# A new order of side jobs on three engines of a state-space scan, and two state products in separate column groups

## The diff under test

The lists of ScalarE, TensorE and VectorE are put into another order. `exps(1)` is cut so that its first four exponentials stand ahead of `z_silu`; `seed(2)` goes ahead of `dbc_copy` and of six exponentials; `xnT_scale` goes ahead of `set_next_diag` and `softplus_in`; the copies of `xb` go ahead of the second half of `exps(2)`; the exponentials of the next chunk's first tile start after one `ut_copy` and not after two. On TensorE the projections of x move from units 6 and 7 to 5 and 6, `x_proj`, `dt_proj` and `x_transpose` to earlier units, the output projection to a later one, and `n_sum` of tiles 2, 3 and 0 stands amid its unit and not behind it. The PSUM ring's table `JOBS_IN` follows. On VectorE `softplus_sum` comes a unit earlier and `residual` two later. The product for the middle state gets a column of its own in `tri`, so that it takes all 128 rows where it took 64.

```diff
--- before.py
+++ after.py
@@ -47,7 +47,7 @@
 SPAN = P // 2
 TIME_ROW, MID_ROW = 32, 96
 KU = TIME_ROW + BT
-EDGE = HT + 1
+EDGE = HT + 2
 HN = 8
 NU = ET * NB
 DBC = 96
@@ -99,7 +99,7 @@
     return divmod(u, NB)
 
 
-JOBS_IN = {"z": 0, "xp": 2, "dt": 3, "xt": 5, "x": 6, "conv": 8, "u": 10}
+JOBS_IN = {"z": 0, "xp": 2, "xt": 3, "dt": 4, "x": 6, "conv": 8, "u": 10}
 FRONT_0 = {"xt": 0, "x": 1, "conv": 3, "xp": 5, "dt": 6, "u": 8}
 FRONT_1 = {"xt": 12, "x": 13, "conv": 15}
 FRONT = 17
@@ -112,7 +112,7 @@
     if k == 1 and kind in FRONT_1:
         return FRONT_1[kind] + i
     m = k - {"z": 0, "xp": 1, "dt": 1, "u": 1, "xt": 2, "x": 2, "conv": 2}[kind]
-    gone = 5 if m == GC - 2 and kind == "u" or m == GC - 1 else 0
+    gone = 5 if m == GC - 2 and kind == "u" or m == GC - 1 else 1 if m == GC - 2 and kind == "dt" else 0
     return FRONT + JOBS * m + JOBS_IN[kind] + i - gone
 
 
@@ -608,41 +608,43 @@
                 square(2, 2)
                 x_norm(2, 2)
 
-            items = [("own", z_silu(0)),
+            items = [("own", exps(1, 0, 4)),
+                     ("own", z_silu(0)),
                      ("own", z_silu(1)),
                      ("front", xc_silu),
                      ("own", exp_ln),
-                     ("own", exps(1, 0, 10)),
+                     ("own", exps(1, 4, 10)),
+                     ("back", seed(2)),
                      ("front", dbc_copy),
                      ("own", exps(1, 10, N)),
-                     ("back", seed(2)),
+                     ("pre", xnT_scale),
                      ("own", set_next_diag),
                      ("front", softplus_in),
-                     ("pre", xnT_scale),
                      ("own", exps(2, 0, 8)),
                      ("front", softplus_ln),
                      ("back", seed(3)),
-                     ("own", exps(2, 8, N)),
                      ("pre", halo_front),
                      ("pre", xb_copy(0)),
+                     ("own", exps(2, 8, N)),
                      ("pre", xb_copy(1)),
                      ("pre", halo_keep),
                      ("own", keep_xc),
-                     ("own", exps(3, 0, 4)),
+                     ("own", exps(3, 0, 8)),
                      ("pre", conv_out(0)),
                      ("own", seed(0)),
-                     ("own", exps(3, 4, N)),
+                     ("own", exps(3, 8, N)),
                      ("pre", conv_out(1)),
                      ("front", ut_copy(0)),
+                     ("front", exps(0, 0, 4)),
                      ("front", ut_copy(1)),
-                     ("front", exps(0, 0, 4)),
+                     ("front", exps(0, 4, 8)),
                      ("front", ut_copy(2)),
                      ("own", seed(1)),
-                     ("front", exps(0, 4, 8)),
+                     ("front", exps(0, 8, 12)),
                      ("front", ut_copy(3)),
-                     ("front", exps(0, 8, 12)),
+                     ("front", exps(0, 12, 14)),
                      ("front", mid_copy),
-                     ("front", exps(0, 12, N)),
+                     ("front", exps(0, 14, N)),
                      ("far", square),
                      ("far", x_norm)]
 
@@ -792,8 +794,8 @@
                         mm = pe.matmul(flat[slot][0:N, :], mv[from_q][from_b][:, :, HT],
                                        ut[from_q][from_b][:], start=True, stop=True)
                         if b:
-                            mm = pe.matmul(flat[slot][MID_ROW:MID_ROW + N, :], mv[q][b - 1][0:SPAN, :, HT - 1],
-                                           ut[q][b - 1][0:SPAN, :], start=True, stop=True)
+                            mm = pe.matmul(flat[slot][MID_ROW:MID_ROW + N, :], mv[q][b - 1][:, :, HT + 1],
+                                           ut[q][b - 1][:], start=True, stop=True)
                     mm.then_inc(s["proj_done"], 1)
                 return f
 
@@ -880,36 +882,36 @@
 
             amid = [(0, "own", z_part(0, 0)),
                     (1, "own", z_part(1, 0)),
-                    (2, "late", out_proj(0, 0)),
-                    (3, "front", x_proj(0)),
-                    (6, "pre", x_part(0, 0)),
-                    (7, "pre", x_part(1, 0)),
-                    (8, "pre", conv(1, 0)),
+                    (2, "front", x_proj(0)),
+                    (3, "late", out_proj(0, 0)),
+                    (4, "back", n_sum(2)),
+                    (5, "pre", x_part(0, 0)),
+                    (6, "pre", x_part(1, 0)),
+                    (7, "pre", conv(0, 0)),
+                    (8, "back", n_sum(3)),
                     (9, "pre", conv(2, 0)),
-                    (10, "pre", conv(3, 0))]
+                    (10, "pre", conv(3, 0)),
+                    (12, "own", n_sum(0))]
 
             items = [(0, "own", z_part(0, 1)),
                      (0, "back", n_sum(1)),
                      (1, "own", z_part(1, 1)),
-                     (2, "late", out_proj(0, 1)),
-                     (2, "late", out_proj(1, 0)),
-                     (2, "late", out_proj(1, 1)),
-                     (3, "front", x_proj(1)),
-                     (4, "back", n_sum(2)),
-                     (4, "front", dt_proj),
-                     (5, "pre", x_transpose),
-                     (6, "pre", x_part(0, 1)),
-                     (7, "pre", x_part(1, 1)),
-                     (7, "pre", conv(0, 0)),
+                     (2, "front", x_proj(1)),
+                     (2, "pre", x_transpose),
+                     (3, "late", out_proj(0, 1)),
+                     (3, "front", dt_proj),
+                     (4, "late", out_proj(1, 0)),
+                     (4, "late", out_proj(1, 1)),
+                     (5, "pre", x_part(0, 1)),
+                     (6, "pre", x_part(1, 1)),
                      (7, "pre", conv(0, 1)),
+                     (8, "pre", conv(1, 0)),
                      (8, "pre", conv(1, 1)),
-                     (8, "back", n_sum(3)),
                      (9, "pre", conv(2, 1)),
                      (9, "front", b_transpose),
                      (10, "pre", conv(3, 1)),
                      (11, "front", u_block(0)),
                      (12, "front", u_block(1)),
-                     (12, "own", n_sum(0)),
                      (13, "front", u_block(2)),
                      (14, "front", u_block(3)),
                      (15, "front", mid_state)]
@@ -1072,9 +1074,9 @@
 
             items = [(1, "back", gate(1)),
                      (3, "own", zero_carry),
-                     (4, "late", residual),
                      (5, "back", gate(2)),
-                     (6, "front", softplus_sum),
+                     (5, "front", softplus_sum),
+                     (6, "late", residual),
                      (7, "front", correction),
                      (8, "front", step_size),
                      (9, "back", gate(3)),
@@ -1723,6 +1725,8 @@
         tri[carry:carry + N, 0:HT] = BETA ** (steps + 1.0)
         tri[time:time + HT, 0:HT] = within
     tri[0:N, HT] = BETA ** float(BT)
+    tri[0:N, HT + 1] = BETA ** float(HT)
+    tri[TIME_ROW:SPAN, HT + 1] = within[:, HT - 1]
     tri[TIME_ROW:KU, HT] = -BETA ** (BT - 1.0 - np.arange(BT))
     again = np.ones((P, NX, TT), np.float32)
     again[:, :, 0] = 0.0
```

## What the kernel has to compute

```python
def _block(x, ...):
    xb, z = split(x @ in_w.T)
    xb = silu(causal_conv(xb, 4 taps) + cb)
    delta, Bm, Cm = split(xb @ xp_w.T)
    delta = softplus(delta @ dtw.T + dtb)
    dA = exp(delta[..., None] * -exp(a_log))
    mi = delta[..., None] * Bm[:, :, None, :] * xb[..., None]
    for t in steps:                       # h, v: 512 x 16
        v = BETA * v + mi[t]              # BETA = 0.6
        h = dA[t] * h + v
        y[t] = sum_n(h * Cm[t])
    return ((y + dp * xb) * silu(z)) @ ow.T

for i in range(2):
    x = x + _block(rmsnorm(x), ...)
x = layernorm(x0 + x)
x = layernorm(x + experts(x))
```

## Where the time went without the edit

| what | value |
|---|---|
| time, median of three runs | 2770.91 us |
| profiled execution, its time | 2785.01 us |
| profiled execution, its span | 2782.9 us |
| mean granted TensorE clock | 0.879 of full |
| TensorE matmul busy | 2403.8 us, 86% |
| TensorE weight load busy | 1326.9 us, 48% |
| VectorE busy | 1899.4 us, 68% |
| ScalarE busy | 1772.1 us, 64% |
| GpSimd busy | 1979.1 us, 71% |

### Its profile

The page is one execution under the profiler, slowest core; times in us unless marked ns, Lnnn a source line. Parts: engine busy times, 40 slices in busy tenths (PEclk is TensorE's granted clock), DMA queues, the critical chain, the costliest instruction groups (busy, mean ns, idle before and its releaser), DMA issues. The chain is left out here.

```text
span 2782.9 us, 35571 instructions
## 1 busy us (share of the span) xinstructions
PE 2403.8 (86%) x10344; PEld 1326.9 (48%) x10344; DVE 1899.4 (68%) x3026; ACT 1772.1 (64%) x3962; POOL 1979.1 (71%) x1039
## 2 busy tenths in 40 slices
PE   6989989899999999989989899999999884529994
PEld 3444444444444444444444444444444433516662
DVE  1777777777777777767767777777777894563222
ACT  5777767777777777767767777777777761302213
POOL 0688877887877887777777788887877893016773
PEclk8999999999999999989989999999999976559997
DMA  4588778888888888878878878888878898404546
GB/s 133 92 147 143 136 138 145 150 147 145 146 145 145 146 148 160 153 138 155 148 142 144 148 137 148 146 147 146 148 143 146 149 163 187 167 15 88 99 102 151
DMA packets 294127, 388.04 MB, mean 139 GB/s; under 512 B 16800, under 2 KB 206496, under 8 KB 293984
## 3 DMA queue, kind: packets, MB, share of 16 engines
q0 software_dynamic: 215120, 255.89, 60.5%
q1 hardware_dynamic: 77344, 130.65, 13.7%
q10 hardware_dynamic: 1584, 0.54, 0.1%
HBM read 122.26 MB, written 34.08 MB: 56 GB/s over the span
## 5 line engine op out<-in xcount | busy, mean ns | idle before, releaser
L1123 POOL TENSOR_TENSOR da<-da,cb 128x1024 f32<-128x1024 f32 x512 | 1425.6, 2784 | 417.6 <-DVE first L1027 255.7
L1022 DVE TENSOR_TENSOR_SCAN da<-da,pv 128x512 f32<-128x512 f32 x1024 | 1194.0, 1208 | 17.7
L577 ACT ACTIVATE da<-dl,rate 128x256 f32<-128x256 f32 x2048 | 851.0, 497 | 173.2 <-PE pY L841 167.0
L813 PE MATMUL pv<-mv,ut 64*128 64x256 f32 x4096 | 792.3, 467 | 29.2 <-DVE da L1022 13.1
L813 PEld LDWEIGHTS pv<-mv,ut 64*128 64x128 f32 x4096 | 338.8, 202 | 479.3 <-issue 271.2
L1016 DVE TENSOR_TENSOR pv<-pv,first 128x16 f32<-128x16 f32 x512 | 91.6, 179 | 374.0 <-PE pv L813 365.3
L687 PE MATMUL pp<-xnT,w_in 128*128 128x256 f32 x1024 | 327.3, 448 | 21.4 <-ACT xnT L453 21.4
L718 PE MATMUL pp<-xb,wdiag 128*128 128x256 f32 x1024 | 284.0, 407 | 37.2 <-ACT xb L461 36.9
L841 PE MATMUL pY<-da,ident 128*128 128x256 f32 x512 | 163.4, 448 | 125.1 <-ACT pY L414 75.1
L687 PEld LDWEIGHTS pp<-xnT,w_in 128*128 128x128 f32 x1024 | 197.1, 214 | 143.2 <-issue 80.7
L718 PEld LDWEIGHTS pp<-xb,wdiag 128*128 128x128 f32 x1024 | 181.2, 193 | 127.0 <-issue 62.4
(11 more groups left out here) (163 smaller groups left out, 2683.5 us busy)
## 6 DMA issues: line engine op xcount, KB each, us to landing
da<-da POOLq DMA_DIRECT2D x128, 1024.0 KB, 8.8
cb<-c_rows SPq DMA_DIRECT2D x128, 512.0 KB, 5.9
da<-da POOLq DMA_DIRECT2D x128, 512.0 KB, 5.5
da<-da POOLq DMA_DIRECT2D x128, 256.0 KB, 8.2
xo<-seq SPq DMA_DIRECT2D x32, 256.0 KB, 6.8
seq<-xo SPq DMA_DIRECT2D x32, 256.0 KB, 2.2
w<-in_w SPq DMA_DIRECT2D x16, 512.0 KB, 5.8
x_in<-seq SPq DMA_DIRECT2D x31, 256.0 KB, 5.9
```

What stands on the lines that cost most here:

```text
L577: ins_ = act.activation(da[et][:, :, n, :], dl[q][:, et, :].rearrange("p (b t) -> p b t", b=NB), ACT.Exp, scale=rate[c // NC][:, et, n:n + 1])
L813: return pe.matmul(pv[u % 2][:, to, k * HT:(k + 1) * HT], ut[q][b][rows, et * P:(et + 1) * P], mv[q][b][rows, to, 0:HT], start=True, stop= ...
L1022: dve.tensor_tensor_scan(a[:, to], a[:, to], v[:, to], 0.0, ALU.mult, ALU.add).then_inc(s["scan_done"], 1)
L1123: pool.tensor_tensor(h, h, cb[:, b, :], ALU.mult).then_inc(s["p_done"], 1)
```

## Forecast, written ahead of the run

No engine is full; in-order TensorE, stopping for side jobs that wait for ScalarE, mostly ends last in a chunk. Of 6.3 plus 2.7 us a chunk about 3.5 stays, 110 us over 31 chunks: 2660 us, range 2585 to 2735.

## Timing with the edit

Change in run time: -3.3%.

The kernel after takes 2679.71 us (median of four runs, 2675.22 to 2684.61), the kernel before 2770.46 us in the same comparison. The ratio is 0.967, with a 95% interval of 0.9648 to 0.9692: 91 us or 3.3% faster.

What follows compares the result with a forecast made beforehand.

Steps and rivals of the forecast that it cites:

- 5.5 us a chunk aside for losses: Over a scan chunk, somewhat over half of the 9.0 us won is given back and about 3.5 us kept.
- the sums in mid-unit: On TensorE, sums now ahead of VectorE's half product can meet a reduction DMA not landed; unfavourable case some 2 us, three times a chunk.
- The overlap itself: Third, carried and middle state products, all of 128 rows in different columns, overlap on TensorE: about 0.9 us from each of three blocks.
- There VectorE is rarely the one that waits: At the state products, the 2.7 us a chunk from overlap comes where VectorE seldom waits, so not all counts.
- Parts taken as a sum: Per scan chunk, 6.3 us from two removed TensorE stops and 2.7 us from overlapping products were added to 9.0 us.
- The earlier seed, 2.5 + 1.0 us a chunk: TensorE's third sum finds its seed done: its 2.54 us wait goes, and its matmuls take 1.02 us instead of 2.07.
- The copy of xb, 2.8 us a chunk: Copies ahead of the third tile's exponentials, projections one unit earlier: the convolution's 2.76 us wait on TensorE goes.
- What is given back: Losses per chunk from later third-tile exponentials and from sums in mid-unit: somewhat over half of 9.0 us.
- the later boundary of tile 2: On ScalarE, the third tile's exponentials end 1.5 us later because the copies of xb go ahead of them.
- The sum, 3.5 us a chunk: Net gain kept per scan chunk after losses, about 3.5 us of 9.0; over 31 chunks 110 us.

## Afterwards

### Why the prediction came out right, and where it did not

The time was forecast as 2660 us within 2585 to 2735, and 2679.71 us was measured. The main cause is that the two state products of a block overlap on TensorE, since the middle state's now takes 128 rows like the other, on an order that lets the overlap count. The new order alone took 2742.95 us, 28 us under the kernel before (ratio 0.9907); with the overlap on it the kernel took 2679.71, 63 us less. The forecast had the total about right and the shares wrong, so that its closeness is in part luck. It set 5.5 us a chunk aside for losses. Of what it named, the sums in mid-unit took 29 us, 0.9 a chunk. A stop that it did not name, TensorE's for `xnT`, took 78 us, 2.5 a chunk. Nor did it have the gain at the end of tile 0, where VectorE waited 62 us in all for the exponentials of tile 1 before and 0.9 with the new order alone; which of the moves did that was not isolated. Below, a tile is four of the sixteen units of a chunk, and waits "in all" are over the whole scan.

- **The overlap itself: right.** The forecast was 0.9 us less from each of three blocks. The two products of a block, once 0.98 us apart, now start 0.01 us apart, and at the full clock the pair takes 1.05 us where it took 2.02. In the old order tile 3, where they run, fell by 2.5 us, from 16.12 to 13.64. Both kernels write them to PSUM rows from 0 and from 96 on, so they had separate column groups before as well; what changed is that both now take 128 rows. The Trainium skill says in "TensorEngine Tiling (Array Packing)", section Key Properties, that different tiles of the array run in parallel, while a change of the tiling mode drains it. The trace agrees for the first: the same two products ran one after the other while one took 64 rows and the other 128, and together once both took 128. That it was a drain that held them apart no run here shows.
- **"There VectorE is rarely the one that waits": wrong.** In tile 3 of the kernel before, VectorE waited 43 us in all for v, and 60 us at its end, 1.9 us a chunk, for ScalarE's exponentials for the next chunk's tile 0. ScalarE came late to these, since it waited 187.3 us for the state products. With the overlap alone the two waits are 0.9 and 7.0 us. With the new order alone the wait at the end is down to 19.5 us, but the one for v is 104.5 us; the overlap on top of it brings that to 38.2, 66 us less where the kernel's time fell by 63. Its forecast size, 2.7 us a chunk before losses, was there 63 us over 31 chunks, 2.0.
- **Parts taken as a sum: wrong.** In the old order the overlap alone made the kernel slower, 2802.96 us, ratio 1.0095 (1.0052 to 1.0138). Tile 3 was shorter by 2.5 us, but the DMA that the sum of tile 1 needs had not landed when TensorE came to it, so TensorE, which works in order, stood with that sum at the start of tile 0, 79.8 us in all against 16.4. All behind it came late: the projections of z, the output projection, the projection of dbc, ScalarE's copy of it and the last six exponentials of tile 1. VectorE's wait for v in tile 0 rose from 55 to 144 us, and tile 0 grew by 3.3 us. With that sum one unit later the kernel took 2688.56 us, and with the later sum but no overlap 2749.23 us. The new order does not move that sum. It puts the projection of dbc ahead of the output projection and VectorE's residual two units later, and in the old order with the overlap these two moves gave 2731.04 us, 72 of the 123 us that lie between 2802.96 and 2679.71; the rest is not split up.
- **The earlier seed, 2.5 + 1.0 us a chunk: wrong.** The wait for the seed did go, from 75.1 us to none. But the same change put the step projection into unit 3 behind the transposition of x in the PSUM ring, and so behind ScalarE's scaling of `xnT`, which stands behind all the exponentials of tile 1. TensorE now waits there, 55.1 us in all, up to 3.7 us at a time. The stop changed its name. The sum behind it took 1.94 us (median of 32), no less than the 1.75 before, and tile 1 became longer, 20.35 us against 18.34. With the step projection put ahead of the transposition again, the kernel took 2601.39 us, 78 us less, that sum 1.13 us and tile 1 18.13 us. Even that is only 0.2 us under the kernel before; other jobs moved into tile 1 and out of it too, and their shares were not separated.
- **The copy of xb, 2.8 us a chunk: the wait right, its size right by luck.** The 36.9 us that the convolution's matmuls waited are gone, and tile 2 fell from 18.46 to 15.48 us. But 36.9 us are 1.2 us a chunk: the 2.76 us that the forecast took for every chunk is one of the six long waits among 28, and the other 22 are at most 1.35 us. Only the first of the two copies moves ahead of the exponentials, not both as the forecast and the description of the change say; that one is what the convolution's first half needs. Put back alone, it made the kernel 87 us slower, 2767.18 us, but tile 2 only 0.7 us longer, with most of the loss in tiles 0 and 1. So most of the 3.0 us of tile 2 was not shown to be this copy's; what else in the new order gave it was not isolated.
- **What is given back: half right.** The sum of tile 0 in mid-unit does meet a DMA that has not landed, 63.9 us in all. With the three sums back behind their units the kernel took 2650.66 us, 29 us less. But the later boundary of tile 2 that the forecast also charged did not come: VectorE waits 0.0 us at the end of tile 1. The sum, 3.5 us a chunk, was measured as 3.0.

The clock explains part of the price of such a stop. The view of windows of the kernel after, around the step projection at 1087.69 us (length, busy times of TensorE, weight load, VectorE, ScalarE, GpSimd, granted clock, DMA share, GB/s):

```profile
1084.00:1088.00 4.00, 2.19 (x11) 1.32 (x12) 3.81 (x7) 3.48 (x10) 3.87 (x4) 0.97 0.57 77
1088.00:1092.00 4.00, 4.00 (x15) 2.48 (x14) 0.00 (x0) 2.17 (x5) 3.39 (x3) 0.50 0.89 130
1092.00:1096.00 4.00, 4.00 (x15) 2.33 (x13) 1.78 (x3) 3.97 (x7) 0.64 (x1) 0.68 0.78 132
1096.00:1100.00 4.00, 4.00 (x22) 2.26 (x20) 3.96 (x4) 1.32 (x4) 2.96 (x2) 1.00 0.79 135
```

TensorE stood idle for 1.81 us, and then the granted clock was 0.50, the lower of its two levels (1.2 and 2.4 GHz), and full again only from 1096 us on. VectorE computed nothing from 1088 to 1092 us, and waited 6.29 us in a piece for its next product. So VectorE was held up for longer than the 1.8 us of the stop, which fits the 78 us that the step projection's wait was worth against 55 us of it in the list. With that stop gone the sum behind it took over 1.9 us in 1 of 32 chunks, against 16 of 32.

### What to carry to other kernels

In a pipeline of in-order engines a shorter stage is worth only what the next in-order wait lets through: before adding a gain, look for the job at the start of the next stage whose DMA doesn't land any sooner, and move that job first. When a wait is taken away by an earlier job, ask what the job now in its place waits for; in the list of waits the old name vanishes and a new one of like size stands there. And read what a critical engine waits for at the ends of stages as well as its largest wait.

### What the hardware showed that was not expected

VectorE's busy time rose by 50 us with the same instructions. One addition, `dl<-dl,tmp`, with both inputs in SBUF, alone takes 61.5 us more (39.0 to 100.5 in all). In the kernel before it starts ahead of GpSimd's product, in the kernel after behind it. Timeline of the kernel before:

```profile
1224.60 1.22 DVE L953 TENSOR_TENSOR dl<-dl,tmp 128x1024 f32<-128x1024 f32 x1
...
1224.78 3.25 POOL L1123 TENSOR_TENSOR da<-da,cb 128x1024 f32<-128x1024 f32 x1 [1.69 <-DVE first L1027]
```

and of the kernel after:

```profile
1163.54 2.35 POOL L1125 TENSOR_TENSOR da<-da,cb 128x1024 f32<-128x1024 f32 x1 [2.04 <-DVE first L1029]
1163.70 3.27 DVE L955 TENSOR_TENSOR dl<-dl,tmp 128x1024 f32<-128x1024 f32 x1
```

Whichever starts first runs at its own speed (1.22 us, 2.35 us), and the other takes longer than that, by 0.90 us (GpSimd) or 2.05 us (VectorE), about what the first still had to run (1.04 and 2.19 us). The Trainium skill, "SBUF — State Buffer", section "SBUF: two separate sides", says that VectorE and GpSimd share a port pair which the one that starts first holds for its whole instruction, if VectorE's has two SBUF inputs and GpSimd's reads SBUF too. The trace agrees. The median of this addition went from 1.22 to 3.26 us over its 32 executions, and ScalarE's logarithm waits 63.4 us for it. The new order puts `gate(2)` directly ahead of this addition: in the four other kernels with that order its mean was 3.0 to 3.5 us, and in the five kernels with the addition in its old unit 1.2 to 1.3 us. What that costs the kernel was not tried.
